# The duplicates of the NNMF loop: copies of h from VectorE to ScalarE, duplicates of nu from ScalarE to DMAs

## Chip, core and metric

The kernel runs on one core of one Trainium2 chip, in float32 throughout. The metric is the time on the device in microseconds, the median over the runs of one kernel. The engines are written PE (TensorE), DVE (VectorE), ACT (ScalarE), POOL (GpSimd) and SP (SyncE, which here only issues DMAs).

## What is computed

Two layers run one after the other on x of 8 images, 96 channels, 56 x 56 pixels. The first is a convolution and linear attention block with an MLP. The second is a convolutional non-negative factorisation, then again a norm and an MLP. Only the factorisation, with 25 iterations per image, is touched here:

```python
def nnmf_conv(x, w):
    wp = jnp.abs(w)
    wp = wp / jnp.maximum(wp.sum(axis=(1, 2, 3), keepdims=True), EPS)
    wt = transpose_kernel(wp, HEADS)                      # 6 groups of 16 channels, 3 x 3
    x = x / jnp.maximum(x.sum(axis=1, keepdims=True), EPS)
    h = jnp.full((x.shape[0], cout, x.shape[2], x.shape[3]), 1.0 / cout, x.dtype)
    def step(h, _):
        recon = conv2d(h, wt, HEADS)
        nu = x / jnp.maximum(recon, EPS)
        h = h * conv2d(nu, wp, HEADS)
        h = h / jnp.maximum(h.sum(axis=1, keepdims=True), EPS)
        return (h, None)
    h, _ = lax.scan(step, h, None, length=ITERS)          # ITERS = 25
    return h
```

## The kernel before

The kernel has four stages: `prep` and `mix` (weights and the first layer), `nnmf` (the loop above) and `tail` (the norm and MLP behind it). Only `nnmf` is touched.

In `nnmf` each image is a set of six channel groups (`G`), and the groups are worked on in three **pairs** k = 0, 1, 2 (`PAIRS`). Four images (`IMG`) go round in turn, b = 0 to 3, so that four independent chains overlap. One image's iteration is called a **turn** and numbered m: 4 images x 25 iterations = 100 turns (`HALF`), two halves of four images, 200 turns (`TURNS`). A turn has three **steps**, one per pair. Every engine runs its own program over the same steps in the order of its function `step(m, b, k)`; semaphores hold the engines together, and each engine does its instructions strictly in its own order. `slots` writes out the first and last iteration of each half and puts the others into a hardware loop with four turns per pass.

In a step, work of several turns is interleaved. The names used below, each with the turn it works on in step (m, k):

- **PE**: `recon(m+1, k)` writes the first convolution into PSUM tile `pr` (two buffers, by step parity), then `update(m, k)` writes the second into `pu` (one buffer), and in step k = 1 `total(m-1)` writes the channel sum into `pz`. Both convolutions go through `conv` (lines 923 and 928), so they are told apart by the tile.
- **ACT**: the three activations of `inverse` (lines 983, 985, 987) make the guess `y` of 1/recon for turn m+1, pair k; then the two copies of `fan` (lines 999, 1000) make the column-shifted duplicates in `nu` of the pair before; in step k = 1 also `inverse` on `pz` for turn m-1 (tile `ys`, the same three lines).
- **POOL**: in step k = 0 the last two sums of `total(m-1)` (line 1050, waits for the third pair of h), then `recon(m+1, k)` (line 1031, nu = x times y), and in step k = 2 the first two sums of `total(m)` (lines 1039 and 1042).
- **DVE**: `update(m, k)` (line 1102, two instructions, h times pu), `recon(m+1, k)` (lines 1090 and 1095, one Newton step, the last factor of nu), `normalise(m-2, k)` (line 1128, h times 1/sum, and then lines 1132 and 1133, the copies), and in step k = 2 `total(m-1)` (lines 1108 and 1111).
- **SP** loads the four x images, waits, loads the next four when the last iteration has read the old ones, and stores the results `hs` of each image.

The two kinds of duplicates: h is held twice, on partitions 0 to 63 and 64 to 127, each half with rows shifted by one, so that a matmul over 128 partitions sees two neighbouring rows of blocks. `update` and `normalise` write only the odd rows (`rows`), and the rows between are completed by copying from the other half. nu is held with a second version in index 1, moved by one block column and across the halves. h of pair k is needed by PE's `recon` of the same image one iteration later; the duplicates of nu are needed by PE's `update` of the same turn, three steps after DVE wrote nu.

PE's `recon` waits for nu of two steps before (its `pr` buffer must be free) and for the completed h; PE's `update` waits for the duplicates of nu and for DVE's `update` of the step before (`pu` has one buffer).

Of the kernel before, what the change touches and what calls it, by code (L numbers as in the profile page):

```python
# [24 lines left out]
ACT = mybir.ActivationFunctionType  # L25
# [18 lines left out]
G = 6  # L44
# [752 lines left out]
def nnmf(nc, Wt, xb_d, ha_d):  # L797
# [6 lines left out]
    with ExitStack() as ctx:  # L804
# [3 lines left out]
        def sem(name):  # L808
            return ctx.enter_context(nc.semaphore(name))
# [20 lines left out]
        zeros_set, h_upper, h_ready = sem("zeros_set"), sem("h_upper"), sem("h_ready")  # L830
        recon_full, recon_logged, y_ready, t_ready, nu0_ready, nu_ready, fan_ready = (
            sem("recon_full"), sem("recon_logged"), sem("y_ready"), sem("t_ready"), sem("nu0_ready"), sem("nu_ready"),
            sem("fan_ready"))
# [20 lines left out]
        def final(m):  # L854

            return isinstance(m, int) and m // IMG % ITERS == ITERS - 1

        def turn(f, m, b, d, *k):

# [22 lines left out]
        with nc.Block() as block:  # L882
            @block.sync
            def _(sp):
                def load(b, image):
                    for n, p in enumerate(B_POS):
                        q = b_block(*p)
                        sp.dma_start(x[q * GC:(q + 1) * GC, b, :, :],
                                     xb_d[image].rearrange("(g c) p n -> p c g n", c=GC)[n]).then_inc(x_loaded[b], 16)

                for b in range(IMG):
                    load(b, b)
                for half in range(B // IMG):
                    for b in range(IMG):
                        m = (half + 1) * HALF - IMG + b
                        if m + IMG < TURNS:
                            sp.wait_ge(nu0_ready, PAIRS * m + PAIRS)
                            load(b, (half + 1) * IMG + b)
                    for b in range(IMG):
                        m = (half + 1) * HALF - IMG + b  # L900
                        sp.wait_ge(norm_ready, PAIRS * m + PAIRS)
                        for n, p in enumerate(A_POS):
                            q = a_block(*p)
                            sp.dma_start(ha_d[half * IMG + b].rearrange("(g c) p n -> p c g n", c=GC)[n],
                                         hs[q * GC:(q + 1) * GC, :, :]).then_inc(hs_stored, 16)
                sp.wait_ge(hs_stored, LOADS * B)

            @block.tensor
            def _(pe):
# [22 lines left out]
                def recon(m, b, k):  # L932
                    u = m * PAIRS + k
                    wait(pe, nu_ready, u - 1)
                    pe.wait_ge(h_ready, u + 1)
                    if isinstance(m, int) and m % HALF < IMG:
                        n = m // HALF * IMG + b
                        pe.wait_ge(h_upper, b + 1 if n < IMG else IMG + (n - IMG) * PAIRS + k + 1)

                    def moving(i, d):  # L940
                        at = (0, IB, IB - 1)[d]
                        return h[:, b, 2 * k + i, :].rearrange("p (j w) -> p j w", w=ROW)[:, :, at:at + IB]
                    conv(pr[(b * PAIRS + k) % 2][:, :, 0:NB].rearrange("p g (j i) -> p g j i", i=IB),
                         lambda i: ma[:, 2 * k + i, MID, :], lambda i: ma[:, 2 * k + i, SIDES, :], moving, recon_full)

                def update(m, b, k):
                    u = m * PAIRS + k
                    pe.wait_ge(fan_ready, 2 * u + 2)
                    wait(pe, update_used, G // PAIRS * u)

                    def moving(i, e):
                        v = nu[:, (b * PAIRS + k) % NUB, i].rearrange("p w (j i) -> p j w i", i=IB)
                        return v[:, 1 + e:1 + e + 2 * JA - 1:2, :, 0:IA]
                    conv(pu[:, :, 0:JA * 2 * IA].rearrange("p g (j w i) -> p g j w i", w=2, i=IA),
                         lambda i: mb[:, 2 * k + i, 0, :], lambda i: mb[:, 2 * k + i, 1, :], moving, update_full)
# [22 lines left out]
            def _(act):  # L978
# [16 lines left out]
                def fan(m, b, k):  # L995

                    act.wait_ge(nu_ready, m * PAIRS + k + 1)
                    v = nu[:, (b * PAIRS + k) % NUB]
                    nact(v[0:64, :, 1, :], v[64:128, :, 0, :], ACT.Copy).then_inc(fan_ready, 1)  # L999
                    nact(v[64:128, :, 1, 0:NB - 1], v[0:64, :, 0, 1:NB], ACT.Copy).then_inc(fan_ready, 1)  # L1000

                def total(m, b):
                    act.wait_ge(sum_full, m + 1)
# [3 lines left out]
                def step(m, b, k):  # L1007
                    turn(recon, m, b, 1, k)
                    if k == 0:
                        fan(m, b, PAIRS - 1)  # L1010
                    else:
                        turn(fan, m, b, 1, k - 1)
                    if k == 1:
                        turn(total, m, b, -1)

                for k in range(PAIRS):
                    recon(0, 0, k)
                    if k > 0:
                        fan(0, 0, k - 1)
                slots(act, step)  # L1020
                total(TURNS - 1, IMG - 1)

# [1 line left out]
            def _(pool):  # L1024
# [27 lines left out]
                def renew(m, b, k):  # L1052

                    if final(m) and m + IMG < TURNS:
                        n = IMG + (m // HALF * IMG + b) * PAIRS + k + 1
# [25 lines left out]
            def _(dve):  # L1081
# [32 lines left out]
                def normalise(m, b, k):  # L1114
# [4 lines left out]
                    if final(m):  # L1119
# [3 lines left out]
                        V.tensor_tensor(windows(hs[:, pair(k)]), own, windows(r), ALU.mult).then_inc(norm_ready, 1)  # L1123
                        if m + IMG < TURNS:
                            dve.wait_ge(norm_ready, PAIRS * m + k + 1)
                            fill_h(V, b, pair(k), False).then_inc(h_ready, 1)
# [14 lines left out]
                dve.wait_ge(zeros_set, 2)  # L1141
                V.memset(h[:].rearrange("p b g (j i) -> p (b g j) i", i=IB)[:, :, IA:IB], 0.0).then_inc(zeros_set, 1)
                for b in range(IMG):
                    fill_h(V, b, slice(0, G), False).then_inc(h_ready, PAIRS)

                def step(m, b, k):
                    update(m, b, k)
# [293 lines left out]
```

## Time and profile before

| | |
|---|---|
| runs | 5469.85, 5472.7, 5478.53 us; median 5472.7 us |
| profiled execution | 5473.8 us, of which 5472.0 us are its span |
| PE matmul busy | 4913.0 us (90%) |
| DVE busy | 4838.1 us (88%), of it 646.7 + 509.9 us in the copies of h (lines 1132, 1133) |
| ACT busy | 4105.5 us (75%), of it 557.1 + 556.7 us in the copies of nu (lines 999, 1000) |
| POOL busy | 2777.7 us (51%) |
| the loop | from about 1140 to 5085 us of the span |
| granted TensorE clock | 0.971 on average, 1.00 in the loop's windows |

The page is one execution; its spans are shares of 5472.0 us. Busy shares over the whole span mix the loop with the stages around it, so for a change in the loop the windows inside the loop are the thing to look at, and then the order of time on each engine in one turn.

### The profile page before, as it was taken

What the parts mean: (1) busy time and instruction counts of PE and PEld (TensorE: products, weight loads), DVE (VectorE), ACT (ScalarE), POOL (GpSimd) and SP (SyncE); (2) the same over time, 40 slices, a digit from 0 to 9 for tenths busy, and PEclk for the clock granted to TensorE, in tenths of its full rate; (3) what the DMA queues carried; (4) which work ended last, traced back from release to release, by engine and by line L of the source; (5) the groups of instructions that cost most, each with busy time, mean ns of one, the idle gap of its engine ahead of it and who ended that gap; (6) DMA issues with size and microseconds to landing.
All of it is one profiled execution on the core that took longest, in us unless ns stands there. A gap on an engine that the chain in (4) does not pass through costs nothing. (4 is left out here: it accounts for less than half of the span.)

```text
span 5472.0 us, 71005 instructions
## 1 busy us (share of the span) xinstructions
PE 4913.0 (90%) x23730; PEld 2303.4 (42%) x23730; DVE 4838.1 (88%) x5917; ACT 4105.5 (75%) x4972; POOL 2777.7 (51%) x1767
## 2 busy tenths in 40 slices
PE   5899998778999999999999899999999999998699
PEld 3444444334444444444444444444444444443244
DVE  5888888579999999999999899999999999998453
ACT  2666666667888888888888788888888888887465
POOL 0222222255666666666666666666666666665232
PEclk8999999889999999999999999999999999999799
DMA  2111110030000000000000400000000000000431
GB/s 56 37 37 36 41 40 28 19 50 0 0 0 0 0 0 0 0 0 0 0 0 0 68 10 0 0 0 0 0 0 0 0 0 0 0 0 16 104 82 54
DMA packets 37764, 92.63 MB, mean 17 GB/s; under 512 B 19744, under 2 KB 32320, under 8 KB 32320
## 3 DMA queue, kind: packets, MB, share of 16 engines
q1 hardware_dynamic: 35904, 72.49, 6.1%
q10 hardware_dynamic: 1792, 19.27, 1.3%
q8 instruction: 38, 0.62, 0.1%
q14 instruction: 30, 0.25, 0.0%
HBM read 50.79 MB, written 40.28 MB: 17 GB/s over the span
## 5 line engine op out<-in xcount | busy, mean ns | idle before, releaser
L1031 POOL TENSOR_TENSOR nu<-x,y 128x870 f32<-128x870 f32 x600 | 1289.4, 2149 | 1452.0 <-ACT y L987 1446.7
L923 PE MATMUL pu<-nu,mb 128*64 128x392 f32 x4800 | 963.2, 515 | 289.2 <-DVE h L1102 287.7
L923 PE MATMUL pr<-h,ma 128*64 128x435 f32 x4800 | 1005.9, 531 | 19.6 <-DVE nu L1095 10.2
L983 ACT ACTIVATE y<-pr,cst 128x870 f32<-128x870 f32 x600 | 591.4, 986 | 558.7 <-PE pr L928 558.6
L928 PE MATMUL pr<-h,ma 128*64 128x435 f32 x4800 | 1004.1, 530 | 0.0
L928 PE MATMUL pu<-nu,mb 128*64 128x392 f32 x4800 | 958.3, 512 | 0.0
L923 PEld LDWEIGHTS pu<-nu,mb 128*64 128x64 f32 x4800 | 384.3, 134 | 814.6 <-issue 768.1
L1095 DVE SCALAR_TENSOR_TENSOR nu<-pr,nu 128x870 f32<-128x870 f32 x600 | 639.6, 1066 | 37.6 <-POOL nu L1031 17.0
L1132 DVE COPY h<-h 64x840 f32<-64x840 f32 x576 | 646.7, 1123 | 19.7
L1102 DVE TENSOR_TENSOR h<-h,pu 128x392 f32<-128x392 f32 x1200 | 621.3, 559 | 32.7 <-PE pu L928 14.8
L1090 DVE SCALAR_TENSOR_TENSOR pr<-pr,y 128x870 f32<-128x870 f32 x600 | 639.4, 1066 | 7.1 <-ACT y L987 7.1
L985 ACT ACTIVATE y<-y,cst 128x870 f32<-128x870 f32 x600 | 613.2, 1022 | 19.4
L999 ACT ACTIVATE nu<-nu 64x870 f32<-64x870 f32 x600 | 557.1, 928 | 75.6 <-DVE nu L1095 62.4
L928 PEld LDWEIGHTS pr<-h,ma 128*64 128x64 f32 x4800 | 413.2, 134 | 473.3 <-issue 473.3
L923 PEld LDWEIGHTS pr<-h,ma 128*64 128x64 f32 x4800 | 413.9, 135 | 470.4 <-issue 451.3
L928 PEld LDWEIGHTS pu<-nu,mb 128*64 128x64 f32 x4800 | 412.8, 136 | 429.1 <-issue 419.1
L1128 DVE TENSOR_TENSOR h<-h,pz 128x840 f32<-128x840 f32 x576 | 587.7, 1020 | 0.0
L987 ACT ACTIVATE y<-y 128x870 f32<-128x870 f32 x600 | 558.1, 930 | 19.0
L1000 ACT ACTIVATE nu<-nu 64x868 f32<-64x868 f32 x600 | 556.7, 928 | 14.7
L1133 DVE COPY h<-h 64x840 f32<-64x840 f32 x576 | 509.9, 885 | 7.8
L1050 POOL TENSOR_TENSOR gs<-gs,h 128x420 f32<-128x420 f32 x400 | 489.7, 1224 | 33.7 <-DVE h L1102 2.1
L660 POOL TENSOR_TENSOR hid<-xc 96x448 f32<-96x448 f32 x112 | 106.9, 986 | 705.4 <-ACT xc L621 436.2
(164 smaller groups left out, 5715.9 us busy)
## 6 DMA issues: line engine op xcount, KB each, us to landing
xb_scratch<-xp SPq DMA_DIRECT2D x8, 1305.0 KB, 6.1
x<-xb_scratch SPq DMA_DIRECT2D x64, 163.1 KB, 8.3
ha_scratch<-hs SPq DMA_DIRECT2D x64, 157.5 KB, 3.5
ha<-ha_scratch SPq DMA_DIRECT2D x8, 1260.0 KB, 12.4
xin<-in_x ACTq DMA_DIRECT2D x8, 1176.0 KB, 7.3
x<-in_x SPq DMA_DIRECT2D x8, 1176.0 KB, 7.3
x_scratch<-x SPq DMA_DIRECT2D x8, 1176.0 KB, 5.6
x<-x_scratch SPq DMA_DIRECT2D x8, 1176.0 KB, 7.9
```

Source lines behind the costliest of these rows:

```text
L923: nc.tensor.matmul(banks[half, i], middle(i)[:, half], moving(i, 0), start=True, stop=True, skip_group_check=True)
L928: ins = nc.tensor.matmul(banks[half, i], sides(i)[:, half], moving(i, 2 * s - 1), start=False, stop=True, skip_group_check=True)
L983: nact(guess, psum, ACT.Relu, bias=const(Wt, "neg_eps", 128)).then_inc(logged, 1)
L985: nact(guess, guess, ACT.Ln, bias=const(Wt, "eps", 128)).then_inc(logged, 1)
L987: nact(guess, guess, ACT.Exp, scale=-1.0).then_inc(done, 1)
L999: nact(v[0:64, :, 1, :], v[64:128, :, 0, :], ACT.Copy).then_inc(fan_ready, 1)
L1031: P.tensor_tensor(nu[:, (b * PAIRS + k) % NUB, :, 0, :], x[:, b, pair(k)], y[:, (b * PAIRS + k) % 2], ALU.mult).then_inc(nu0_ready, 1)
L1090: V.scalar_tensor_tensor(out=p, in0=p, scalar=EPS, in1=y[:, i], op0=ALU.max, op1=ALU.mult).then_inc(t_ready, 1)
L1095: V.scalar_tensor_tensor(out=v, in0=p, scalar=2.0, in1=v, op0=ALU.subtract, op1=ALU.mult, reverse0=True).then_inc(nu_ready, 1)
L1102: V.tensor_tensor(item, item, pu[:, i, 0:JA * 2 * IA].rearrange("p (j w i) -> p j w i", w=2, i=IA), ALU.mult).then_inc(update_used, 1)
L1128: V.tensor_tensor(own, own, windows(r), ALU.mult).then_inc(norm_ready, 1)
L1132: V.tensor_copy(every[0:64, :, 2::2, :], every[64:128, :, 1::2, :])
```

## The change

In `normalise`, DVE no longer makes the two copies that complete h. ACT makes them, in a new function `double`, which waits for `norm_ready` of the same pair. ACT no longer makes the two duplicates of nu; SP issues a DMA for each, in a new function `fan`, and PE's `update` waits for a semaphore per buffer of nu (`fanned`). The loads and stores of SP's program move from an order of their own into the same step order, behind the `fan` DMAs of the third pair.

```diff
+                def fan(m, b, k):
+                    r = (b * PAIRS + k) % NUB
+                    sp.wait_ge(nu_ready, m * PAIRS + k + 1)
+                    sp.dma_start(nu[0:64, r, :, 1, :], nu[64:128, r, :, 0, :]).then_inc(fanned[r], 16)
+                    sp.dma_start(nu[64:128, r, :, 1, 0:NB - 1], nu[0:64, r, :, 0, 1:NB]).then_inc(fanned[r], 16)
+
+                def step(m, b, k):
+                    turn(fan, m, b, 1, k)
+                    if k == PAIRS - 1:
+                        turn(store, m, b, -2)
+                        reload(m, b)
...
-                    pe.wait_ge(h_ready, u + 1)
                     if isinstance(m, int) and m % HALF < IMG:
-                        n = m // HALF * IMG + b
-                        pe.wait_ge(h_upper, b + 1 if n < IMG else IMG + (n - IMG) * PAIRS + k + 1)
+                        pe.wait_ge(h_lower, refills(m, b, k))
+                        pe.wait_ge(h_upper, refills(m, b, k))
+                    else:
+                        pe.wait_ge(h_ready, u + 1 - IMG * PAIRS)
...
-                    pe.wait_ge(fan_ready, 2 * u + 2)
+                    pe.wait_ge(fanned[(b * PAIRS + k) % NUB], 24 * (m - b) + 32 * ((b * PAIRS + k) // NUB + 1))
...
-                    act.wait_ge(nu_ready, m * PAIRS + k + 1)
-                    v = nu[:, (b * PAIRS + k) % NUB]
-                    nact(v[0:64, :, 1, :], v[64:128, :, 0, :], ACT.Copy).then_inc(fan_ready, 1)
-                    nact(v[64:128, :, 1, 0:NB - 1], v[0:64, :, 0, 1:NB], ACT.Copy).then_inc(fan_ready, 1)
+                def double(m, b, k):
+
+                    if final(m):
+                        if m + IMG < TURNS:
+                            act.wait_ge(h_lower, refills(m + IMG, b, k))
+                            act.wait_ge(h_ready, m * PAIRS + k)
+                            act.sem_inc(h_ready, 1)
+                        return
+                    act.wait_ge(norm_ready, m * PAIRS + k + 1)
+                    every = windows(h[:, b, pair(k)])
+                    nact(every[0:64, :, 2::2, :], every[64:128, :, 1::2, :], ACT.Copy)
+                    nact(every[64:128, :, 0:JB - 1:2, :], every[0:64, :, 1::2, :], ACT.Copy).then_inc(h_ready, 1)
...
                     turn(recon, m, b, 1, k)
                     if k == 0:
-                        fan(m, b, PAIRS - 1)
+                        turn(double, m, b, -3, PAIRS - 1)
                     else:
-                        turn(fan, m, b, 1, k - 1)
+                        turn(double, m, b, -2, k - 1)
                     if k == 1:
                         turn(total, m, b, -1)
...
-                    dve.wait_ge(norm_ready, PAIRS * m + k + 1)
-                    every = windows(h[:, b, pair(k)])
-                    V.tensor_copy(every[0:64, :, 2::2, :], every[64:128, :, 1::2, :])
-                    V.tensor_copy(every[64:128, :, 0:JB - 1:2, :], every[0:64, :, 1::2, :]).then_inc(h_ready, 1)
```

Where this puts the instructions on ACT is seen at steps k = 1 and k = 2 of one turn. `pr`, `pu`, `pz` are the PSUM tiles above; the words in brackets are the semaphores an instruction waits for. ACT before:

```order
L983 ACTIVATE y<-pr0,cst 128x870 [waits recon_full]
L985 ACTIVATE y<-y,cst 128x870 [waits recon_logged]
L987 ACTIVATE y<-y 128x870 [waits recon_logged]
L999 ACTIVATE nu<-nu 64x2x435 [waits nu_ready]
L1000 ACTIVATE nu<-nu 64x2x434
L983 ACTIVATE ys<-pz1,cst 128x420 [waits sum_full]
L985 ACTIVATE ys<-ys,cst 128x420 [waits sum_logged]
L987 ACTIVATE ys<-ys 128x420 [waits sum_logged]
L983 ACTIVATE y<-pr1,cst 128x870 [waits recon_full]
```

ACT now, at the same place:

```order
L1007 ACTIVATE y<-pr0,cst 128x870 [waits recon_full]
L1009 ACTIVATE y<-y,cst 128x870 [waits recon_logged]
L1011 ACTIVATE y<-y 128x870 [waits recon_logged]
L1029 ACTIVATE h<-h 64x2x14x30 [waits norm_ready]
L1030 ACTIVATE h<-h 64x2x14x30
L1007 ACTIVATE ys<-pz1,cst 128x420 [waits sum_full]
L1009 ACTIVATE ys<-ys,cst 128x420 [waits sum_logged]
L1011 ACTIVATE ys<-ys 128x420 [waits sum_logged]
L1007 ACTIVATE y<-pr1,cst 128x870 [waits recon_full]
```

The two copies stand in the same place, but they wait for `norm_ready`, which DVE raises one instruction after the `nu_ready` they waited for. On DVE, the last step of a turn (k = 2) reads, before:

```order
L1102 TENSOR_TENSOR h<-h,pu 128x14x2x14 [waits update_full]
L1102 TENSOR_TENSOR h<-h,pu 128x14x2x14
L1090 SCALAR_TENSOR_TENSOR pr0<-pr0,y 128x2x435 [waits y_ready]
L1095 SCALAR_TENSOR_TENSOR nu<-pr0,nu 128x2x435 [waits nu0_ready,t_ready]
L1128 TENSOR_TENSOR h<-h,pz1 128x2x14x30
L1132 COPY h<-h 64x2x14x30 [waits norm_ready]
L1133 COPY h<-h 64x2x14x30
L1108 SCALAR_TENSOR_TENSOR pz0<-pz0,ys 128x420 [waits ys_ready]
L1111 SCALAR_TENSOR_TENSOR pz0<-pz0,ys 128x420 [waits ts_ready]
```

and now:

```order
L1130 TENSOR_TENSOR h<-h,pu 128x14x2x14 [waits update_full]
L1130 TENSOR_TENSOR h<-h,pu 128x14x2x14
L1118 SCALAR_TENSOR_TENSOR pr0<-pr0,y 128x2x435 [waits y_ready]
L1123 SCALAR_TENSOR_TENSOR nu<-pr0,nu 128x2x435 [waits nu0_ready,t_ready]
L1156 TENSOR_TENSOR h<-h,pz1 128x2x14x30
L1136 SCALAR_TENSOR_TENSOR pz0<-pz0,ys 128x420 [waits ys_ready]
L1139 SCALAR_TENSOR_TENSOR pz0<-pz0,ys 128x420 [waits ts_ready]
```

Only the copies are gone from DVE. SP had no work inside the loop; around the switch to the second four images its program now reads:

```order
L913 DMA nu<-nu 64x2x435 [waits nu_ready]
L914 DMA nu<-nu 64x2x434
L907 DMA ha_scratch<-hs 16x6x420 [waits norm_ready]
L907 DMA ha_scratch<-hs 16x6x420 x7
L894 DMA x<-xb_scratch 16x6x435 [waits nu0_ready]
L894 DMA x<-xb_scratch 16x6x435 x7
```

There the stores of one image and the loads of another stand ahead of the next turn's `fan` on SP's one queue.

## Rows read from the trace of the kernel before

**Rows 1.** Windows, 200 us: us, PE, PEld, DVE, ACT, POOL busy, PEclk, DMA share, GB/s.

```profile
2000.00:2200.00 200.00, 187.07 (x1036) 86.20 (x1034) 196.16 (x238) 166.72 (x185) 121.65 (x71) 1.00 0.00 0
```

**Rows 2.** Timeline of DVE in the loop: start us, us, engine, line, operation, count, [idle].

```profile
2072.55 1.07 DVE L1095 SCALAR_TENSOR_TENSOR nu<-pr,nu 128x870 f32<-128x870 f32 x1
2073.53 1.02 DVE L1128 TENSOR_TENSOR h<-h,pz 128x840 f32<-128x840 f32 x1
2074.59 1.32 DVE L1132 COPY h<-h 64x840 f32<-64x840 f32 x1
2075.92 0.59 DVE L1133 COPY h<-h 64x840 f32<-64x840 f32 x1
```

**Rows 3.** Timeline of DVE, the same instruction sixty turns apart.

```profile
1524.27 0.58 DVE L1108 SCALAR_TENSOR_TENSOR pz<-pz,ys 128x420 f32<-128x420 f32 x1
...
2693.04 0.58 DVE L1108 SCALAR_TENSOR_TENSOR pz<-pz,ys 128x420 f32<-128x420 f32 x1
```

**Rows 4.** Timeline of PE over one turn, first half of each convolution.

```profile
2071.68 1.61 PE L923 MATMUL pu<-nu,mb 128*64 128x392 f32 x8 [1.40 <-DVE h L1102]
...
2074.49 0.90 PE L962 MATMUL pz<-gs,blk 128*64 128x420 f32 x4
2075.19 1.66 PE L923 MATMUL pr<-h,ma 128*64 128x435 f32 x8
...
2078.13 1.59 PE L923 MATMUL pu<-nu,mb 128*64 128x392 f32 x8
...
2080.91 1.66 PE L923 MATMUL pr<-h,ma 128*64 128x435 f32 x8
```

**Rows 5.** The page's costliest groups: count, busy us, mean ns, idle before.

```profile
L1132 DVE COPY h<-h 64x840 f32<-64x840 f32 x576 | 646.7, 1123 | 19.7
```

**Rows 6.** Timeline of ACT in the same turn.

```profile
2073.65 0.93 ACT L999 ACTIVATE nu<-nu 64x870 f32<-64x870 f32 x1 [0.34 <-DVE nu L1095]
...
2075.56 0.61 ACT L983 ACTIVATE ys<-pz,cst 128x420 f32<-128x420 f32 x1
...
2076.88 0.55 ACT L987 ACTIVATE ys<-ys 128x420 f32<-128x420 f32 x1
2078.36 0.99 ACT L983 ACTIVATE y<-pr,cst 128x870 f32<-128x870 f32 x1 [0.93 <-PE pr L928]
...
2080.43 0.93 ACT L987 ACTIVATE y<-y 128x870 f32<-128x870 f32 x1
```

**Rows 7.** Timeline of POOL in the loop, with copies of h beside it.

```profile
2081.44 2.29 POOL L1031 TENSOR_TENSOR nu<-x,y 128x870 f32<-128x870 f32 x1 [5.99 <-ACT y L987]
...
2086.93 2.56 POOL L1050 TENSOR_TENSOR gs<-gs,h 128x420 f32<-128x420 f32 x2
2089.46 2.02 POOL L1031 TENSOR_TENSOR nu<-x,y 128x870 f32<-128x870 f32 x1
```

**Rows 8.** Timeline of all engines in the loop's first turns, before any copy of h.

```profile
1153.53 2.05 POOL L1031 TENSOR_TENSOR nu<-x,y 128x870 f32<-128x870 f32 x1 [3.36 <-ACT y L987]
...
1158.84 2.09 POOL L1050 TENSOR_TENSOR gs<-gs,h 128x420 f32<-128x420 f32 x2
...
1160.89 2.04 POOL L1031 TENSOR_TENSOR nu<-x,y 128x870 f32<-128x870 f32 x1
...
1163.04 1.06 DVE L1095 SCALAR_TENSOR_TENSOR nu<-pr,nu 128x870 f32<-128x870 f32 x1 [2.01 <-POOL nu L1031]
```

**Rows 9.** DMA issues: KB each, median us from issue to landing.

```profile
x<-xb_scratch SPq DMA_DIRECT2D x64, 163.1 KB, 8.3
...
ma<-wn SPq DMA_DIRECT2D x108, 6.0 KB, 1.8
```

**Rows 10.** Timeline of SP's queue: the first loads of x, merged.

```profile
1100.89 21.08 SPq L888 DMA_DIRECT2D x<-xb_scratch  x32
```

**Rows 11.** Issues of two tiles' DMAs on SP: ns min/median/max, first and last start.

```profile
L904 SPq DMA_DIRECT2D ha_scratch<-hs x64: 315/753/1163, 3080.3 to 5084.3; - x64
...
L888 SPq DMA_DIRECT2D x<-xb_scratch x64: 311/428/2096, 1100.9 to 3079.8; - x64
```

More of the change, by code:

```diff
@@ L829, in nnmf @@
         hs_stored = sem("hs_stored")
[L830 to L833, printed above, removed]
+        zeros_set, h_upper, h_lower = sem("zeros_set"), sem("h_upper"), sem("h_lower")
+        h_ready = sem("h_ready")
+        recon_full, recon_logged, y_ready, t_ready, nu0_ready, nu_ready = (
+            sem("recon_full"), sem("recon_logged"), sem("y_ready"), sem("t_ready"), sem("nu0_ready"), sem("nu_ready"))
+        fanned = [sem(f"fanned{i}") for i in range(NUB)]
         update_full, update_used, gs_step = sem("update_full"), sem("update_used"), sem("gs_step")
@@ L856, in final, with refills @@
             return isinstance(m, int) and m // IMG % ITERS == ITERS - 1
+        def refills(m, b, k):
+            n = m // HALF * IMG + b
+            return b + 1 if n < IMG else IMG + (n - IMG) * PAIRS + k + 1
         def turn(f, m, b, d, *k):
@@ L889, in load, with reload, store @@
                                      xb_d[image].rearrange("(g c) p n -> p c g n", c=GC)[n]).then_inc(x_loaded[b], 16)
[L891 to L900, printed above, removed]
+                def reload(m, b):
+                    if final(m) and m + IMG < TURNS:
+                        sp.wait_ge(nu0_ready, PAIRS * m + PAIRS)
+                        load(b, m // HALF * IMG + b + IMG)
+                def store(m, b):
+                    if final(m):
                         sp.wait_ge(norm_ready, PAIRS * m + PAIRS)
@@ L903, in _ @@
                             q = a_block(*p)
-                            sp.dma_start(ha_d[half * IMG + b].rearrange("(g c) p n -> p c g n", c=GC)[n],
+                            sp.dma_start(ha_d[m // HALF * IMG + b].rearrange("(g c) p n -> p c g n", c=GC)[n],
                                          hs[q * GC:(q + 1) * GC, :, :]).then_inc(hs_stored, 16)
+                def fan(m, b, k):
[8 more added lines that the diff above has]
+                        reload(m, b)
+                for b in range(IMG):
+                    load(b, b)
+                for k in range(PAIRS):
+                    fan(0, 0, k)
+                slots(sp, step)
+                store(TURNS - 2, IMG - 2)
+                store(TURNS - 1, IMG - 1)
                 sp.wait_ge(hs_stored, LOADS * B)
@@ L993, in recon @@
                     inverse(y[:, i], pr[i][:, :, 0:NB], recon_logged, y_ready, u)
-                def fan(m, b, k):
-                    act.wait_ge(nu_ready, m * PAIRS + k + 1)
-                    v = nu[:, (b * PAIRS + k) % NUB]
-                    nact(v[0:64, :, 1, :], v[64:128, :, 0, :], ACT.Copy).then_inc(fan_ready, 1)
-                    nact(v[64:128, :, 1, 0:NB - 1], v[0:64, :, 0, 1:NB], ACT.Copy).then_inc(fan_ready, 1)
+                def double(m, b, k):
+                    if final(m):
+                        if m + IMG < TURNS:
[7 more added lines that the diff above has]
+                    nact(every[64:128, :, 0:JB - 1:2, :], every[0:64, :, 1::2, :], ACT.Copy).then_inc(h_ready, 1)
                 def total(m, b):
@@ L1017, in _ @@
                     recon(0, 0, k)
-                    if k > 0:
-                        fan(0, 0, k - 1)
                 slots(act, step)
@@ L1054, in renew @@
                     if final(m) and m + IMG < TURNS:
-                        n = IMG + (m // HALF * IMG + b) * PAIRS + k + 1
+                        n = refills(m + IMG, b, k)
                         pool.wait_ge(norm_ready, m * PAIRS + k + 1)
@@ L1125, in normalise @@
                             dve.wait_ge(norm_ready, PAIRS * m + k + 1)
-                            fill_h(V, b, pair(k), False).then_inc(h_ready, 1)
+                            fill_h(V, b, pair(k), False).then_inc(h_lower, 1)
                         return
                     V.tensor_tensor(own, own, windows(r), ALU.mult).then_inc(norm_ready, 1)
-                    dve.wait_ge(norm_ready, PAIRS * m + k + 1)
-                    every = windows(h[:, b, pair(k)])
-                    V.tensor_copy(every[0:64, :, 2::2, :], every[64:128, :, 1::2, :])
-                    V.tensor_copy(every[64:128, :, 0:JB - 1:2, :], every[0:64, :, 1::2, :]).then_inc(h_ready, 1)
                 for i in range(2 * G):
@@ L1143, in _ @@
                 for b in range(IMG):
-                    fill_h(V, b, slice(0, G), False).then_inc(h_ready, PAIRS)
+                    fill_h(V, b, slice(0, G), False).then_inc(h_lower, 1)
                 def step(m, b, k):
```

## The prediction

> **What bounds the kernel now.** I looked first at the windows inside the loop. In 200 us DVE is busy 196.2, PE 187.1, ACT 166.7 and POOL 121.7 [rows 1]: DVE has no air, the others have. Next came the order of time on DVE: behind the last factor of nu (L1095) stand the normalisation (L1128) and the two copies of h, each starting as the one before ends [rows 2]. The pace: the same instruction stands at 1524.27 and, sixty turns later, at 2693.04 [rows 3], so a turn takes 1168.77 / 60 = 19.48 us. PE shows the reverse side: once a turn its `update` waits 1.40 us for DVE's update of h [rows 4]. So DVE sets that pace.
>
> How fast could PE go by itself? From start to start where it does not wait: 2.94 us for `recon` (2075.19 to 2078.13), 2.78 for `update` (to 2080.91), 2.81 for the update ahead of the channel sum (2071.68 to 2074.49) and 0.70 for the sum [rows 4]. A turn has three pairs: 3 x 2.94 + 2 x 2.78 + 2.81 + 0.70 = 17.89 us.
>
> **What leaves DVE.** The page counts 576 first copies [rows 5], which is 192 turns of three pairs; so 192 of the 200 turns change. A pair of copies takes 0.59 us each undisturbed and 1.32 for the one that meets POOL [rows 2], 1.9 us a step here. Without three such pairs DVE has 19.48 - 3 x 1.9 = 13.8 us of work in a turn and is no longer the bound. Some other loop of dependences then sets the turn, and I looked for the longest.
>
> **What ACT gets.** Two copies for two copies, in the same place of its program. Two nu copies take from 2073.65 to the next instruction at 2075.56, 1.91 us [rows 6]. A copy of h has 840 columns, not 870; between 420 and 870 columns the same activation goes from 0.55 to 0.93 us [rows 6], 0.84 ns a column, so the pair takes 1.86. That the rows of h are runs of 30 elements is not shown for ACT. I keep the bounds 0.90 and 1.32 us for one copy (the slow end is DVE's worst row [rows 2]) and take the low one, since DVE's own 0.59 us was reached with the same short runs. ACT's work in a turn does not grow.
>
> **The wait that is new.** The copies waited for nu; now they wait for the normalisation behind it on DVE, one instruction later. Behind them on ACT are queued, in step k = 1, the three activations on the channel sum and then the activations of pair k = 2. POOL waits for those, and POOL's program has there its longest unbroken piece: `recon` of pair 2, four sums, `recon` of the next turn's pair 0. DVE needs that last product for nu of pair 0, and the normalisation of pair 0 follows it. This closes a loop of exactly one turn. Its length, link by link:
>
> - DVE, nu of pair 0 to the end of the normalisation: 2072.55 to 2074.55, 2.00 us [rows 2].
> - DVE to ACT: nu ends at 2073.62, ACT starts at 2073.65, 0.03 [rows 2, 6].
> - ACT, two copies of h: 1.86 (above).
> - ACT, three activations on the sum: 2075.56 to 2077.43, 1.87 [rows 6].
> - ACT, three activations of pair 2: 2078.36 to 2081.36, 3.00 [rows 6].
> - ACT to POOL: 2081.36 to 2081.44, 0.08 [rows 6, 7].
> - POOL, `recon` of pair 2 to the end of `recon` of pair 0: 1153.53 to 1162.93, 9.40 where no copies run [rows 8].
> - POOL to DVE: 1162.93 to 1163.04, 0.11 [rows 8].
>
> The sum is 18.35 us. It is longer than PE's 17.89, so I expect ACT's queue, with POOL behind it, and not PE, to set the turn. PE's own data is no obstacle: it may start `recon` of pair 2 as soon as nu of pair 0 is written (1.07 us into the loop), its result reaches ACT 3.17 us after that (2075.19 to 2078.36 [rows 4, 6]), at about 4.3 to 4.4, and ACT is busy with copies and sum until 2.00 + 0.03 + 1.86 + 1.87 = 5.76.
>
> POOL's 9.40 is a choice. With copies of h beside it the same piece took 2081.44 to 2091.48, 10.04 us; the pair of sums took 2.56 instead of 2.09 [rows 7, 8]. I take 9.40 because those copies no longer run on DVE. The Trainium skill, page "SBUF — State Buffer", section "Who interferes with whom", states it as a rule: DVE copies in a two-port mode and GpSimd exclude each other for a whole instruction, while ScalarE waits for nobody and nobody for it. By that rule the 0.64 us goes with the copies, as I took it; were it due to something that stays, the sum would be 18.99, a rival below. The trace agrees in part: POOL's sums lost 0.47 us, less than a whole undisturbed copy.
>
> **What the DMAs cost.** Each step now has two DMAs, 64 partitions x 2 runs x 435 x 4 bytes = 217.5 KB each. They hide as long as they land before PE needs them. The tightest loop through them takes two turns: PE update 2.78, recon 2.94, update 2.81, sum 0.70, recon to ACT 3.17, then 3.00 + 0.08 + 9.40 + 0.11 + 1.07 as above: 26.06 us plus D, the time from nu to landed. At 18.35 us a turn D may be 36.70 - 26.06 = 10.6 us. The trace has no transfer inside SBUF. Low bound: 1.8 us, the smallest DMAs [rows 9]. High bound: the loads of x, the same 1740-byte runs, land after 8.3 us for 163.1 KB [rows 9]; if all of it were transfer, two in series give 2 x 8.3 x 217.5 / 163.1 = 22.1 us. I take a value near the low end, because 8.3 us is the time of loads queued behind one another: SP issued 32 of them in 21.08 us [rows 10], 0.66 us each, a stream of 247 KB/us. So D = 2 x 0.33 (issues, [rows 11] near their minimum) + 1.8 + 435 / 247 = 4.2 us, hidden with 6 us to spare.
>
> At the switch of images SP's queue also holds 8 stores (0.75 us each at the median) and 8 loads (0.43) ahead of the next `fan` [rows 11], 9.4 us on two turns; elsewhere only one of the two kinds. The stores start some 6 us before the next nu is written, so most of it is covered; bounds 0 and 2 x 9.4 = 19 us, I take 3. At the start the 32 loads are issued by 1121.97 [rows 10], well before the turns of [rows 8]; nothing is lost.
>
> **Sum.** The gain is 192 x (19.48 - 18.35) = 217 us. From the profiled execution's 5473.8 us: 5473.8 - 217 + 3 = 5259.8. That execution lay 1.1 us above the median of the runs, so the prediction is 5259 us.
>
> **Rivals.**
>
> *PE sets the turn.* If one link above is shorter than I read it (ACT starts its next activation before the last has ended, or the copies are cheaper), the loop drops below PE's 17.89 us. Then 192 x 1.59 = 305 us are gained: 5473.8 - 305 + 3 - 1.1 = 5171 us. Against it: it takes 0.46 us off a sum of measured links. The Trainium skill, "Perfetto Trace Analysis", section "Identifying the Most-Contended Engine", has the rule that points here: relieve the engine with the highest occupancy, then look at the next. The windows agree on which engine is first and that PE follows [rows 1]; the loop above says that neither of them is the bound afterwards. Chance 0.12.
>
> *POOL stays slow.* POOL's piece keeps its 10.04 us: a turn of 18.99, 192 x 0.49 = 94 us gained, 5382 us. The same would come of some 0.06 us more at each of ten hand-overs. Chance 0.12.
>
> *ACT's copies of h are slow.* At 1.32 us each the loop takes 18.35 + 2 x 1.32 - 1.86 = 19.13 us; that gains 192 x 0.35 = 67 us, 5409 us, and a little more brings no change. Chance 0.07, of which 0.04 lie within 0.2%.
>
> *The DMAs come late; slower.* This decides from D = 2 x 19.48 - 26.06 = 12.9 us on. Each further us of D adds 0.5 us a turn, 96 us in all; at D = 22.1 a turn takes 24.1 us and the kernel 5473.8 + 192 x 4.6 + 3 - 1.1 = 6359 us. For it: three pairs of transfers in every turn where the loop had none (a DMA share of 0.00 in [rows 1]). Against it: the stream rate of [rows 10]. Chance 0.09.
>
> **Chances and range.** The forecast keeps 0.60. Faster by over 0.2% (11 us, about what a measurement of this kernel can tell from no change): 0.60 + 0.12 + 0.12 + 0.03 = 0.87; within: 0.04; slower: 0.09. The range takes in the forecast, PE's bound and POOL's, 0.84 together: 5165 to 5390 us.
>
> **What would show it.** Right: turns of about 18.35 us; DVE down to some 75% in the loop's windows with its idle time ahead of L1123 waiting for POOL; POOL's long piece at 9.4 us; ACT waiting for DVE's normalisation in step k = 1; PE with a small gap once a turn and none for the DMAs. Wrong: PE without gaps and turns of 17.9 (the first rival); PE's `update` waiting for DMAs (the last); copies of h on ACT well above 0.93 us; DVE still busy above 95%.

## Result and profile after

| | before | after |
|---|---|---|
| median | 5471.27 us (4 runs, 5469.72 to 5478.53) | 5221.12 us (4 runs, 5212.07 to 5224.68) |
| profiled execution, its span | 5473.8, 5472.0 us | 5224.68, 5222.9 us |

The ratio is 0.9538 with a 95% interval of 0.9521 to 0.9554: 250 us faster. The forecast was 5259 us, 38 us too high; its range held.

First the windows inside the loop, in the columns of [rows 1]:

```profile
2000.00:2200.00 200.00, 199.24 (x1104) 82.79 (x1101) 143.90 (x188) 175.57 (x199) 122.81 (x77) 1.00 0.29 73
```

DVE fell from 196.16 to 143.90 us (72%), and PE is now drawn as busy for all but 0.76 us. That does not make PE the bound: in these 200 us it does 1104 matmuls, and 1121 where it is busy throughout (experiment 1). Its slack stands once a turn behind the channel sum, in the timeline of PE:

```profile
2010.98 0.90 PE L986 MATMUL pz<-gs,blk 128*64 128x420 f32 x4
2011.90 1.69 PE L946 MATMUL pr<-h,ma 128*64 128x435 f32 x8
```

From the sum to the next `recon` it is 0.92 us, where PE by itself takes 0.70 [rows 4]. The DMA share of 0.29 is the new duplicates of nu. The turn, as in [rows 3], by DVE's first instruction of `total`, six turns into the loop and ninety turns later:

```profile
1295.96 0.60 DVE L1136 SCALAR_TENSOR_TENSOR pz<-pz,ys 128x420 f32<-128x420 f32 x1
...
2932.83 0.60 DVE L1136 SCALAR_TENSOR_TENSOR pz<-pz,ys 128x420 f32<-128x420 f32 x1
```

1636.87 / 90 = 18.19 us, for 19.48 before and 18.35 forecast. The loop of the forecast on its three engines, from the timeline of all engines:

```profile
2008.55 2.05 POOL L1059 TENSOR_TENSOR nu<-x,y 128x870 f32<-128x870 f32 x1
...
2010.70 1.07 DVE L1123 SCALAR_TENSOR_TENSOR nu<-pr,nu 128x870 f32<-128x870 f32 x1 [2.24 <-POOL nu L1059]
...
2011.68 1.02 DVE L1156 TENSOR_TENSOR h<-h,pz 128x840 f32<-128x840 f32 x1
...
2012.74 0.91 ACT L1029 ACTIVATE h<-h 64x840 f32<-64x840 f32 x1 [1.32 <-DVE h L1156]
2013.66 0.91 ACT L1030 ACTIVATE h<-h 64x840 f32<-64x840 f32 x1
2014.59 0.61 ACT L1007 ACTIVATE ys<-pz,cst 128x420 f32<-128x420 f32 x1
...
2015.91 0.55 ACT L1011 ACTIVATE ys<-ys 128x420 f32<-128x420 f32 x1
2016.37 0.97 ACT L1007 ACTIVATE y<-pr,cst 128x870 f32<-128x870 f32 x1
...
2018.42 0.93 ACT L1011 ACTIVATE y<-y 128x870 f32<-128x870 f32 x1
```

Link by link, forecast in brackets: nu and normalisation 2010.70 to 2012.70, 2.00 (2.00); hop 0.04 (0.03); copies to 2014.59, 1.85 (1.86); sum to 2016.37, 1.78 (1.87); pair 2 to 2019.35, 2.98 (3.00); hop 0.08 (0.08); POOL's piece 9.36 (9.40), which by the same timeline runs from 2019.43 to 2028.79; hop 0.11 (0.11). Together 18.20 us. The sums of waits over 1500 to 2700 us (us in total, times, longest) contain two waits of the loop, the first two lines shown; the third is not part of it:

```profile
DVE nu L1123 <- POOL nu L1059: 221.2, 132, 2.3
...
ACT h L1029 <- DVE h L1156: 90.1, 66, 1.4
DVE h L1130 <- PE pu L951: 80.3, 66, 1.2
```

No wait of PE for a DMA is in that view. DVE waits for POOL twice a turn; the longer wait, for nu of pair 0, is the loop's. The 66 waits of ACT in 66 turns are the one step in three, k = 1, that the forecast named. The page's DMA issues (KB each, us to landing):

```profile
nu<-nu SPq DMA_DIRECT2D x600, 217.5 KB, 3.1
nu<-nu SPq DMA_DIRECT2D x600, 217.0 KB, 3.4
```

**Where the time went.** Both traces are cut at the starts of `total` on DVE. The 185 steady turns, 90 before and 95 after the change of images, gave 114.5 + 125.1 = 239.6 us. The change of images itself (five turns) went from 108.54 to 106.27. Two stretches near the start remain. In the kernel before, the first turns were slow: from its timeline of DVE, the first three `total` and some copies of h between them,

```profile
1174.86 0.59 DVE L1108 SCALAR_TENSOR_TENSOR pz<-pz,ys 128x420 f32<-128x420 f32 x1
...
1200.60 0.59 DVE L1108 SCALAR_TENSOR_TENSOR pz<-pz,ys 128x420 f32<-128x420 f32 x1
...
1213.03 2.45 DVE L1132 COPY h<-h 64x840 f32<-64x840 f32 x1
1215.48 2.30 DVE L1133 COPY h<-h 64x840 f32<-64x840 f32 x1
...
1224.08 0.59 DVE L1108 SCALAR_TENSOR_TENSOR pz<-pz,ys 128x420 f32<-128x420 f32 x1
```

turns of 25.74 and 23.48 us, with copies of 2.45 and 2.30 us where an undisturbed one takes 0.59 [rows 2]. The timeline of POOL has there

```profile
1212.98 2.04 POOL L1031 TENSOR_TENSOR nu<-x,y 128x870 f32<-128x870 f32 x1 [4.53 <-ACT y L987]
1214.98 2.35 POOL L1039 TENSOR_TENSOR gs<-h 128x840 f32<-128x840 f32 x1
```

and each copy ends some 0.45 us behind the POOL product that was under way when it started. The first six turns took 135.75 us, 19 more than six steady ones; after the change they take 110.15, 1 more than six steady ones. The two halves of the change tried alone fit this: with copies on DVE (experiment 2) the first turns are slow too, 25.76 and 23.31 us, and without them (experiment 3) the first turns take no more than the steady 22.1. The very first turn went the other way. From PE's first `recon` to the first `total`: 1113.12 to 1174.86, 61.74 us, before; 1116.73 to 1185.81, 69.08, after. The timeline of all engines after:

```profile
1133.45 0.71 SPq L913 DMA_DIRECT2D nu<-nu  x1
1134.20 0.62 SPq L914 DMA_DIRECT2D nu<-nu  x1
...
1147.97 2.88 PE L946 MATMUL pu<-nu,mb 128*64 128x392 f32 x8 [5.89 <-DMA nu<-nu]
```

The first pair of duplicates, issued from 1133.45 on, let PE go only at 1147.97, 14.5 us later, while a steady pair lands within some 4 us of the first issue. The windows of that time, from 1130 us on, in the columns of [rows 1]:

```profile
1130.00:1140.00 10.00, 6.53 (x22) 2.27 (x24) 5.43 (x5) 0.80 (x1) 0.32 (x1) 0.57 1.08 144
1140.00:1150.00 10.00, 4.11 (x20) 1.32 (x18) 2.14 (x2) 5.00 (x6) 4.04 (x2) 0.77 1.07 186
```

The DMA engines are full there. The loads of x, whose issues ended at 1124.90 by the timeline of SP, are still under way. The kernel before, which issued nothing but these loads between 1100 and 1160 us, shows how long they take:

```profile
1120.00:1130.00 10.00, 1.30 (x10) 0.33 (x8) 9.04 (x5) 4.27 (x6) 4.06 (x2) 0.70 1.08 134
1130.00:1140.00 10.00, 10.00 (x44) 3.52 (x46) 2.92 (x3) 6.39 (x7) 1.74 (x1) 0.79 1.08 136
```

At 134 GB/s the 32 loads of 163.1 KB, 5.3 MB, take some 40 us from the first issue on (an estimate).

### The profile page after: what moved, and what is told of

It is laid out like the page before. It is cut to its first block and busy times, and to the rows that moved or that the text cites. A ratio compares the mean times of both kernels' runs of the same rounds, so it can differ in the third digit from the quotient of the medians.

```text
span 5222.9 us, 71571 instructions
## 1 busy us (share of the span) xinstructions
PE 4919.3 (94%) x23730; PEld 2136.2 (41%) x23730; DVE 3665.9 (70%) x4765; ACT 4017.3 (77%) x4924; POOL 2622.4 (50%) x1767
## 5 line engine op out<-in xcount | busy, mean ns | idle before, releaser
L1059 POOL TENSOR_TENSOR nu<-x,y 128x870 f32<-128x870 f32 x600 | 1227.7, 2046 | 1349.3 <-ACT y L1011 1348.7
L946 PE MATMUL pu<-nu,mb 128*64 128x392 f32 x4800 | 948.1, 511 | 25.9 <-DVE h L1130 17.8
L951 PE MATMUL pu<-nu,mb 128*64 128x392 f32 x4800 | 949.0, 512 | 0.0
L1029 ACT ACTIVATE h<-h 64x840 f32<-64x840 f32 x576 | 523.2, 908 | 270.7 <-DVE h L1156 261.3
L946 PEld LDWEIGHTS pr<-h,ma 128*64 128x64 f32 x4800 | 347.3, 135 | 589.6 <-issue 568.4
L946 PEld LDWEIGHTS pu<-nu,mb 128*64 128x64 f32 x4800 | 368.9, 134 | 520.4 <-issue 486.2
L951 PEld LDWEIGHTS pr<-h,ma 128*64 128x64 f32 x4800 | 365.9, 134 | 520.9 <-issue 518.2
L951 PEld LDWEIGHTS pu<-nu,mb 128*64 128x64 f32 x4800 | 374.3, 136 | 467.3 <-issue 463.0
L1030 ACT ACTIVATE h<-h 64x840 f32<-64x840 f32 x576 | 523.2, 908 | 6.8
L1078 POOL TENSOR_TENSOR gs<-gs,h 128x420 f32<-128x420 f32 x400 | 403.1, 1008 | 35.1 <-DVE h L1130 3.1
L1067 POOL TENSOR_TENSOR gs<-h 128x840 f32<-128x840 f32 x200 | 403.4, 2017 | 9.1 <-DVE h L1130 9.1
L1070 POOL TENSOR_TENSOR gs<-gs 128x420 f32<-128x420 f32 x200 | 216.8, 1084 | 15.7
## 6 DMA issues: line engine op xcount, KB each, us to landing
x<-xb_scratch SPq DMA_DIRECT2D x64, 163.1 KB, 8.5
```

What stands on the lines that cost most here:

```text
L946: nc.tensor.matmul(banks[half, i], middle(i)[:, half], moving(i, 0), start=True, stop=True, skip_group_check=True)
L951: ins = nc.tensor.matmul(banks[half, i], sides(i)[:, half], moving(i, 2 * s - 1), start=False, stop=True, skip_group_check=True)
L1029: nact(every[0:64, :, 2::2, :], every[64:128, :, 1::2, :], ACT.Copy)
L1030: nact(every[64:128, :, 0:JB - 1:2, :], every[0:64, :, 1::2, :], ACT.Copy).then_inc(h_ready, 1)
L1059: P.tensor_tensor(nu[:, (b * PAIRS + k) % NUB, :, 0, :], x[:, b, pair(k)], y[:, (b * PAIRS + k) % 2], ALU.mult).then_inc(nu0_ready, 1)
```

## Experiments

Each kernel is the changed one with the edit shown, unless said otherwise. Times are compared with the 5221.12 us above; each ratio is against the kernel before in the same series of runs.

**1. The sum ahead of the copies on ACT.** In step k = 1 the three activations on `pz` go ahead of the two copies, which takes their 1.78 us out of the loop.

```diff
+                    if k == 1:
+                        turn(total, m, b, -1)
                     if k == 0:
                         turn(double, m, b, -3, PAIRS - 1)
                     else:
                         turn(double, m, b, -2, k - 1)
-                    if k == 1:
-                        turn(total, m, b, -1)
```

> The changed kernel with one exchange on ACT: in step k = 1 the three activations on the channel sum come ahead of the two copies of h, not behind them. Theory (the turn of 18.19 us is set by the loop normalisation, copies, sum, activations of pair 2, POOL, nu): the activations on the sum then run while ACT would wait for the normalisation, pair 2 starts some 0.6 us earlier, the loop drops to about 17.6 us and PE with 17.96 us becomes the bound: 0.23 us x 192 turns = 44 us less, about 5177 us. Rival (PE already sets the turn): within 0.2% of the changed kernel.

Measured: 5161.8 us (5156.7 to 5163.01), ratio 0.9431 (0.9418 to 0.9444), 59 us less, where 44 had been expected with PE's own turn put at 17.96 us. A window in the loop, columns as in [rows 1], and the same POOL instruction one turn apart:

```profile
2000.00:2200.00 200.00, 200.00 (x1121) 140.89 (x1119) 146.04 (x190) 180.06 (x203) 124.89 (x78) 1.00 0.30 75
```

```profile
2001.45 2.04 POOL L1059 TENSOR_TENSOR nu<-x,y 128x870 f32<-128x870 f32 x1 [5.19 <-ACT y L1011]
...
2019.32 2.05 POOL L1059 TENSOR_TENSOR nu<-x,y 128x870 f32<-128x870 f32 x1 [5.19 <-ACT y L1011]
```

PE never stops, and the turn is 17.87 us (17.88 over ninety turns), PE's own 17.89 of the forecast. Less work on ACT this was not: ACT's busy time went up with the pace. So the order in ACT's queue set the 18.19 us, not the amount of work on any engine.

**2 and 3. Each half of the change alone.** The kernel before with the duplicates of nu by DMA and the copies of h still on DVE; and the changed kernel with the duplicates of nu back on ACT, so that ACT makes both kinds. The first edit is against the kernel before, the second against the changed one; `...` stands for lines left out.

```diff
...
+                def step(m, b, k):
+                    turn(fan, m, b, 1, k)
...
-                    if k == 0:
-                        fan(m, b, PAIRS - 1)
-                    else:
-                        turn(fan, m, b, 1, k - 1)
```

> Only the second part of the change: the duplicates of nu by DMAs from SP, the copies of h still on DVE. Theory (DVE was the bound and the DMAs are hidden): turns stay at 19.4 to 19.5 us and the time within 0.5% of the kernel before, 5450 to 5490 us. Rival (the nu copies on ACT cost time before): faster by 1% or more. Rival (the DMAs cost time): slower than 5490 us.

```diff
...
                     if k == 0:
+                        fan(m, b, PAIRS - 1)
                         turn(double, m, b, -3, PAIRS - 1)
                     else:
+                        turn(fan, m, b, 1, k - 1)
                         turn(double, m, b, -2, k - 1)
```

> Only the first part: the copies of h on ACT, and the duplicates of nu there too, no DMAs inside the loop. ACT then has 3 x (2.98 + 1.91 + 1.86) + 1.8 = 22 us of work a turn. Theory: ACT becomes the bound with 22 us or a little more, 192 x 2.6 = 500 us slower than the kernel before, about 5970 us. Rival (ACT has room, since its busy share was 83%): no slower than before.

Measured: 5481.67 us, ratio 1.0012 (1.0001 to 1.0022), for the DMAs alone, and 5956.33 us (two runs), ratio 1.0883 (1.0864 to 1.0903), for ACT alone. The windows, DMAs alone first:

```profile
2000.00:2200.00 200.00, 185.44 (x1026) 73.11 (x1024) 196.19 (x236) 108.71 (x123) 121.70 (x71) 1.00 0.27 69
```

```profile
2000.00:2200.00 200.00, 173.57 (x914) 65.98 (x912) 119.60 (x154) 194.67 (x218) 100.41 (x64) 0.97 0.00 0
```

With the DMAs alone ACT drops from 166.72 to 108.71 us and nothing comes of it, since DVE still stands at 196.19. With ACT doing both, ACT is the engine without air, and a turn takes 22.1 us. The gain is of the pair: the DMAs make room on ACT, the copies use it.

**4. Twice the DMA traffic.** Ahead of each pair of duplicates two more DMAs of the same size, into a buffer that nobody reads; PE waits for all four.

```diff
...
+                    flat = mb[:].rearrange("p g e n -> p (g e n)")[:, 0:2 * NB].rearrange("p (g n) -> p g n", g=2)
+                    sp.dma_start(dum[0:64, r], flat[64:128]).then_inc(fanned[r], 16)
+                    sp.dma_start(dum[64:128, r, :, 0:NB - 1], flat[0:64, :, 1:NB]).then_inc(fanned[r], 16)
                     sp.dma_start(nu[0:64, r, :, 1, :], nu[64:128, r, :, 0, :]).then_inc(fanned[r], 16)
```

> The changed kernel, with two more DMAs of the same size ahead of every fan pair: they carry 217 KB each of unused data, and TensorE waits for all four. Theory (the DMAs have room to spare in the loop, and their traffic costs no engine anything): a fan lands about 1.8 to 3 us later than 4.2 us, against a room of 10.6, so the turn stays at 18.19 us and no more than some 5 to 25 us is added at the start and at the change of images, where other transfers run: 5221 to 5246 us. Rival (the doubled traffic, a DMA share of about 0.58 for 0.29, slows the engines' access to SBUF or lands too late): a turn of 18.4 us or more, 5260 to 5400 us.

Measured: 5235.86 us (5232.94 to 5238.86), ratio 0.9571 (0.9557 to 0.9586), 15 us more.

```profile
2000.00:2200.00 200.00, 199.12 (x1104) 81.58 (x1102) 143.89 (x188) 175.58 (x199) 122.80 (x78) 1.00 0.60 147
```

At a DMA share of 0.60 every engine's busy time is that of 0.29, to 1.3 us, and the turn is 18.19 us over ninety turns. In the profiled executions the five turns at the change of images take 12 us more (118.49 for 106.27). In the loop twice the traffic costs nothing and slows nothing, so the single traffic of the change does not either.

**5. The DMAs one step later.** SP waits for nu of the next pair before it issues a pair's duplicates, which delays them by 4 to 7.3 us.

```diff
-                    sp.wait_ge(nu_ready, m * PAIRS + k + 1)
+                    last = isinstance(m, int) and m == TURNS - 1 and k == PAIRS - 1
+                    sp.wait_ge(nu_ready, m * PAIRS + k + (1 if last else 2))
```

> The changed kernel, but SP issues the two DMAs of a pair only when nu of the next pair is ready, 4 to 7 us later. Theory (the DMAs have about 10 us of room, and PE may run up to 1.3 us late before ACT misses it): within 0.3% of the changed kernel, 5205 to 5237 us. Rival (the DMAs or PE's own pace set the turn): PE loses the 0.6 to 1.2 us by which they are late, 100 to 350 us in all.

Measured: 5267.19 us (5263.92 to 5269.31), ratio 0.9626 (0.9611 to 0.964), 46 us more, which neither theory had. The trace shows where they lie. The steady turn is 18.20 us, as the theory said, with PE just at the edge: here the timeline of DVE, SP and PE for one pair (lines are numbered one higher than in the changed kernel),

```profile
2001.68 1.07 DVE L1124 SCALAR_TENSOR_TENSOR nu<-pr,nu 128x870 f32<-128x870 f32 x1 [0.60 <-POOL nu L1060]
...
2010.05 0.59 SPq L914 DMA_DIRECT2D nu<-nu  x1
2010.68 0.61 SPq L915 DMA_DIRECT2D nu<-nu  x1
...
2014.14 1.61 PE L947 MATMUL pu<-nu,mb 128*64 128x392 f32 x8
```

nu is written at 2002.75 and PE uses the duplicates at 2014.14, 11.4 us later. The sums of waits show PE waiting for these DMAs 23 times, 4.4 us in all, in 66 turns. This is nu of pair 2, whose room is used up. The forecast's 10.6 us was worked out for nu of pair 0. There the duplicates land 8.0 us after nu in this run, still 1.9 us before PE uses them, so that figure was not put to the test. The loss is at the change of images, 144.46 us for 106.27, where the timeline of PE and SP has

```profile
2937.15 2.88 PE L947 MATMUL pu<-nu,mb 128*64 128x392 f32 x8 [6.93 <-DMA nu<-nu]
...
2958.35 0.59 SPq L914 DMA_DIRECT2D nu<-nu  x1
2958.98 0.61 SPq L915 DMA_DIRECT2D nu<-nu  x1
...
2962.46 2.71 PE L947 MATMUL pu<-nu,mb 128*64 128x392 f32 x8 [4.83 <-DMA nu<-nu]
```

Steps are long and uneven there, and the next nu, for which SP now waits, comes late. The rival's waits are real, in five turns of two hundred; what holds that nu up was not taken apart.

**6, 7 and 9. A copy in DVE's idle time.** Ahead of nu of pair 0 DVE idles for 2.24 us. Into this gap went a copy of 64x840 numbers within SBUF, as the change had taken off DVE (6); the same from PSUM (7); and one from PSUM of 64x4 numbers (9).

```diff
...
                     dve.wait_ge(t_ready, u + 1)
+                    if k == 0:
+                        V.tensor_copy(dum[0:64, 1, :], dum[0:64, 0, :])
                     dve.wait_ge(nu0_ready, u + 1)
```

> The changed kernel, with one DVE copy of a plane of 64x840 within SBUF (the kind that the change took off DVE, into a buffer that nobody reads) put into the 2.24 us that DVE idles ahead of the update of nu in every third pair. Alone such a copy took 0.59 us. Theory (such a copy and a GpSimd operation hold each other up, which is what the uncontended 9.4 us piece was counted on): the copy starts just ahead of GpSimd's reconstruction and pushes it back by 0.3 to 0.6 us, or is itself held until that ends; either way the update of nu comes later by 0.2 to 0.6 us and lies on ScalarE's loop: 18.4 to 18.8 us a turn, 5260 to 5340 us. Rival (they run side by side, the long copies of before had another cause): it fits into the gap and the time stays at 5205 to 5237 us.

> Control for the copy in the gap: the same place, the same 64x840 numbers written to the same buffer, but read from PSUM. It should take about 0.95 us, more than the copy within SBUF takes alone, and end before the gap does. Theory (only copies from SBUF to SBUF are in GpSimd's way): the turn stays at 18.19 us, 5205 to 5237 us. Rival (any further work of DVE in that gap costs, because the gap is not free, or DVE and GpSimd always slow each other): 18.4 us or more, 5260 us or above.

Measured: 5282.52 us (5277.59 to 5285.26), ratio 0.9653 (0.9638 to 0.9668), for the copy within SBUF; 5204.91 us (5202.9 to 5209.55), ratio 0.9513 (0.9498 to 0.9527), for the one from PSUM. Timelines of DVE and POOL, first the SBUF copy, then the PSUM copy:

```profile
2020.90 0.59 DVE L1123 COPY dum<-dum 64x840 f32<-64x840 f32 x1
2023.44 1.07 DVE L1126 SCALAR_TENSOR_TENSOR nu<-pr,nu 128x870 f32<-128x870 f32 x1 [1.95 <-POOL nu L1060]
...
2020.96 2.44 POOL L1060 TENSOR_TENSOR nu<-x,y 128x870 f32<-128x870 f32 x1
```

```profile
2021.88 1.03 DVE L1123 COPY dum<-pr 64x840 f32<-64x840 f32 x1
2023.98 1.07 DVE L1126 SCALAR_TENSOR_TENSOR nu<-pr,nu 128x870 f32<-128x870 f32 x1 [1.08 <-POOL nu L1060]
...
2021.91 2.04 POOL L1060 TENSOR_TENSOR nu<-x,y 128x870 f32<-128x870 f32 x1
```

The copy within SBUF is done in 0.59 us and leaves DVE idle for 1.95 more, yet POOL's product beside it takes 2.44 us instead of 2.04. The turns are 18.52 and 18.12 us: 0.40 x 192 = 77 us, and the two kernels differ by 78. The longer copy from PSUM is not in POOL's way. The page "SBUF — State Buffer" of the Trainium skill, section "Who interferes with whom", says of a DVE copy in a two-port mode and GpSimd that whichever issues first holds their shared port pair for its whole instruction and blocks the other. The traces have both orders: POOL is held here for 0.40 us, and DVE's copies are held to 2.45 us in the first turns of before. The 0.40 us are somewhat less than the 0.53 that the copy had still to run when POOL's product began.

The control came out 16 us below the changed kernel and just below the 5205 us at which its theory's range began. The intervals of the two ratios overlap, but the turn of 18.12 us for 18.19 tells them apart. Behind the copy nu starts 0.03 us after POOL's end (2023.95 to 2023.98), where it is 0.10 to 0.11 in the changed kernel. The third copy was to show why:

> The copy from PSUM in the gap, cut down from 64x840 numbers to 64x4. The long one came out a little faster than the changed kernel (5204.9 against 5221.1 us, a turn of 18.12 for 18.19 us): the update of nu behind it started 0.03 us after GpSimd's end, where it had been 0.11. Theory (what counts is that the copy stands between DVE's two waits, for its own product and for GpSimd, so that the later one is all that the update waits for): the tiny copy does the same, 0.03 us and a turn of 18.12 us, 5200 to 5215 us. Rival (what counts is that DVE idled 1.1 us instead of 2.2): the idle time is 2.1 us again, 0.11 us and 18.19 us, 5213 to 5230 us.

Measured: 5205.09 us (5203.55 to 5207.65), ratio 0.951 (0.9497 to 0.9523).

```profile
2020.00 0.15 DVE L1123 COPY dum<-pr 64x4 f32<-64x4 f32 x1
2022.09 1.07 DVE L1126 SCALAR_TENSOR_TENSOR nu<-pr,nu 128x870 f32<-128x870 f32 x1 [1.93 <-POOL nu L1060]
...
2020.01 2.04 POOL L1060 TENSOR_TENSOR nu<-x,y 128x870 f32<-128x870 f32 x1
```

DVE idles 1.93 us and still starts 0.04 us after POOL's end. Pair 2 of the same trace, which also waits for POOL but has no copy, keeps its 0.10. So it is not the length of the idle time; an instruction between the two waits is enough, and 0.07 us a turn on the loop are 13 us in all. What in the hardware makes the difference was not taken apart further.

**8. ACT makes the duplicates in the first turn.** On the kernel of experiment 1; only the three pairs ahead of the loop.

```diff
-                for k in range(PAIRS):
-                    fan(0, 0, k)
                 slots(sp, step)
...
                     recon(0, 0, k)
+                    if k > 0:
+                        fan(0, 0, k - 1)
+                fan(0, 0, PAIRS - 1)
```

> The version with the sum first, with the copies of nu in the very first turn done by ScalarE again, as in the kernel before; all later ones by DMAs. Theory (in the first turn the DMAs queue behind the loads of the images, which run until about 1145 us, and TensorE waits 5.9 us for them): the stretch from the first reconstruction to the first sum falls from about 69 us to about 62, and the time from 5161.8 to 5152 to 5158 us. Rival (the start is set by the loads or by something else that comes with the change): no change, 5159 to 5165 us.

Measured: 5156.64 us (5149.61 to 5158.27), ratio 0.9423 (0.941 to 0.9436). That interval overlaps the one of experiment 1, so the runs alone don't tell them apart. The trace does: from the first `recon` to the first `total` it takes 65.70 us (1112.68 to 1178.38), against 70.79 without the edit (1110.55 to 1181.34), and PE's first `update` starts at 1137.45 us without a wait for a DMA. The expectation was a stretch of about 62 us, so part of the loss stays. The kernel with the DMAs alone (experiment 2) shows 71.28 for the same stretch, the one with ACT alone 61.66. So the loss at the start belongs to the DMAs. This version has the lowest median, though the runs do not set it apart from experiment 1.

## Why the prediction was right, and where it was off

The mechanism held: the loop through DVE, ACT and POOL sets the turn, and its links are as forecast to within 0.09 us each. Around the steady loop the forecast missed gains and losses, which partly cancel.

- **DVE sets the pace before, and the copies take it off.** Right: DVE is at 72% against "some 75%". Experiment 2 shows the other half, that nothing comes of a lighter ACT while DVE is full.
- **The new loop of one turn.** Right, and shown by experiment 1: the order of ACT's queue was changed, no work removed, and the turn fell to PE's 17.88 us. Had PE set the turn (first rival), nothing would have changed. The sign "a small gap once a turn" on PE is there, at 0.22 us.
- **The link "three activations on the sum", 1.87 us.** This is the mis-sized term: 1.78. I took the end of the last activation [rows 6], but the next one starts 0.09 us before it (2015.91 + 0.55 = 2016.46 against 2016.37); in [rows 6] the next one waited for PE, so it couldn't show. The page "ScalarE: Activation LUTs" of the Trainium skill, section "What ACT_TABLE_LOAD costs", gives an overlap of about 93 ns for activations back to back. The trace agrees at this one place, in all 66 turns from 1500 to 2700 us, and not at the copies, of which the second starts 0.01 us after the first ends. The other 0.06 us of the turn are differences of 0.01 to 0.04 on the copies, pair 2 and POOL. Over the 185 steady turns 239.6 us were gained where 1.13 a turn made 209: 31 us more.
- **POOL's 9.40 us.** Right: 9.36. The rival "POOL stays slow" falls, and experiment 6 shows the mechanism, with 0.40 us a turn when a single copy comes back.
- **ACT's copy at 0.90 us.** Right: 0.91, and 1.85 for two. The low end was the one to take.
- **The DMAs.** D was called 4.2 us; in the steady turns the second duplicate lands 4.0 us after nu is written, 4.8 us or more before PE uses it. They are hidden in the loop, as experiments 4 and 5 show from two sides. That the size of D fits is in part luck: one of its terms is the stream of 247 KB/us, and that was the pace at which the loads of x were issued. They moved at 134 to 136 GB/s, about half of that.
- **"At the start the 32 loads are issued by 1121.97; nothing is lost."** This step failed. Issued is not landed: at the 134 GB/s above the loads run until after 1140 us, and the first duplicates shared the DMA engines with them and landed 13.5 us after issue. It cost 7.3 us in the profiled execution, and experiment 8 took 5.1 back.
- **The first turns of before.** Not seen at all. The forecast took every changed turn at 19.48 us and read the first turns only for POOL [rows 8]; the copies that start right after ran into POOL for up to 2 us at a time. Taking them off DVE gave 18 us more than the forecast.
- **The change of images, +3 us.** About right: five turns stand 106.27 - 5 x 18.19 = 15.3 us above steady ones, 4.2 more than before.

The rest, 11 us the other way, lies ahead of the first convolution (3.6), in the last three turns (4.5: 47.97 for 43.50 us, and 47.53 with the DMAs alone, so it goes with them) and behind the loop (3.0). It was not tried further, and the first and last of these differ as much between the other traces. So the errors run both ways: 31 and 18 us of gain, and 7 and 11 us of loss, that the forecast did not have. That the time came out within 38 us owes something to this.

## What to carry to other kernels

When the fullest engine is relieved, the next bound need not be the next fullest engine: follow one datum round the engines' queues until it comes back, and add up the links. ACT stood at 88% and its order still set the turn, so moving one short group ahead of a wait was worth 59 us. A DMA that is hidden in the steady loop should be looked at again where other transfers run, at the start and at the change of data: landing counts there, not issue.

## What the runs showed of the hardware that I had not expected

- A DVE instruction that waits for its own predecessor and for POOL starts 0.10 to 0.11 us after POOL's end; with an instruction of 0.15 us between the two waits, 0.03 to 0.04 us after it (experiment 9).
- On ACT the first activation of a pair, reading `pr`, starts 0.09 us before the last activation on the sum ends, in 66 of 66 turns. The two copies of h do not overlap: the second starts 0.01 us after the first ends.
- When a copy within SBUF and a POOL product meet, the profile shows no wait: the later one is drawn longer, 2.44 for 2.04 us on POOL, up to 2.45 for 0.59 us on DVE. The copy from PSUM, at 1.03 us, leaves POOL at 2.04.
- The loads of x were issued at 247 KB/us and moved at 134 to 136 GB/s, with a DMA share of 1.08.
